# A fused attention and mixture-of-experts kernel: whole first layers ahead of the preceding unit's output layer, stationary rows in the single slots, and another order of the sums on VectorE

**Profile.** How to read it: one execution, slowest core, us unless ns; L and a number is a source line. 1 busy time by engine, 2 the same in 40 slices (tenths; PEclk the granted TensorE clock), 3 DMA queues, 4 the chain that set the end, 5 groups by cost and what they waited for, 6 DMA issues and landing times.

```text
span 924.8 us, 25806 instructions
## 1 busy us (share of the span) xinstructions
PE 760.0 (82%) x9151; PEld 635.0 (69%) x9151; DVE 558.1 (60%) x1139; ACT 409.7 (44%) x793; POOL 468.6 (51%) x624
## 2 busy tenths in 40 slices
PE   5798886778788787738789999999999988897871
PEld 4576665666566565626679999999999866776660
DVE  5988778776867675647874444444444322367773
ACT  4464555454454453222234544444444422444451
POOL 4033236574555554657619997666665422213223
PEclk9899998898989897958999999999999999999995
DMA  7433233333333322479511111222222111236655
GB/s 228 116 77 95 82 83 105 103 108 100 96 86 105 94 82 84 131 261 302 164 44 37 36 27 57 88 87 83 76 87 76 48 42 53 64 108 156 156 106 80
DMA packets 56649, 92.75 MB, mean 100 GB/s; under 512 B 7024, under 2 KB 34928, under 8 KB 56528
## 3 DMA queue, kind: packets, MB, share of 16 engines
q1 hardware_dynamic: 39136, 59.61, 22.5%
q0 software_dynamic: 11216, 23.10, 9.3%
q10 hardware_dynamic: 6176, 8.40, 2.9%
HBM read 59.07 MB, written 32.01 MB: 98 GB/s over the span
## 4 chain that ended last, share of the span: by engine, by line
PE 37%; DVE 11%; issue 4%; ACT 4%; POOL 1%; ACTq 1%; DVEq 0%; POOLq 0%
PE bank L1248 23%; PE bank L1261 12%; DVE bank L1490 2%; DVE wmax L1437 2%; PE bank L1232 1%; DVE cmb L1453 1%; DVE cmb L1457 1%; ACT xh L1304 1%; ACT gh L1288 1%; DVE stc L1461 1%; DVE xl L1497 1%; DVE gl L1483 1%; ACT ysh L1322 1%; ACT lnc L1329 1%; DVE mvc L1466 0%
## 5 line engine op out<-in xcount | busy, mean ns | idle before, releaser
L1248 PE MATMUL bank<-xh,W 128*128 128x256 f16 (+1 forms) x1792 | 298.0, 268 | 32.9 <-DVE xl L1497 32.7
L1248 PE MATMUL bank<-xl,W 128*128 128x256 f16 (+1 forms) x896 | 238.6, 267 | 0.0
L1248 PEld LDWEIGHTS bank<-xh,W 128*128 (+1 forms) x1792 | 176.1, 98 | 62.6 <-issue 20.0
L1261 PE MATMUL bank<-W,gh 128*128 (+1 forms) x824 | 141.4, 276 | 20.0 <-DVE gl L1483 20.0
L1288 ACT ACTIVATE gh<-bank 128x512 f16<-128x512 f32 x103 | 61.3, 596 | 184.8 <-DVE bank L1490 184.8
L1490 DVE SCALAR_TENSOR_TENSOR bank<-sl,w_scale,bank 128x512 f32<-128x512 f32 x103 | 77.7, 754 | 89.5 <-PE bank L1248 88.8
L1569 POOL DMA_INDIRECT yt_scratch<-ysh,dest x71 | 76.9, 1084 | 105.7 <-ACT ysh L1322 62.7
L1261 PE MATMUL bank<-W,gl 128*128 (+1 forms) x412 | 113.6, 276 | 0.0
L1483 DVE TENSOR_TENSOR gl<-bank,gh 128x512 f16<-128x512 f32 x103 | 71.3, 692 | 65.4 <-ACT gh L1288 64.7
L543 POOL DMA_INDIRECT xs_scratch<-xn_all,posi x64 | 93.0, 1454 | 27.5 <-POOL xn_all L538 12.9
L595 PE MATMUL bank<-xnT,wT 128*128 128x256 f32 x384 | 103.1, 424 | 1.9 <-ACT xnT L370 1.9
(11 more groups left out here) (191 smaller groups left out, 1263.1 us busy)
## 6 DMA issues: line engine op xcount, KB each, us to landing
W<-gate_scratch SPq DMA_DIRECT2D x64, 256.0 KB, 5.0
ysh<-yt_scratch SPq DMA_DIRECT2D x16, 512.0 KB, 3.9
xt<-xs_scratch SPq DMA_DIRECT2D x31, 260.0 KB
W<-in_L_ffn_ew_dram ACTq DMA_DIRECT2D x15, 512.0 KB, 5.8
W<-in_L_ffn_ew_dram SPq DMA_DIRECT2D x9, 512.0 KB, 7.9
x_in<-in_L_attn_x_dram SPq DMA_DIRECT2D x16, 256.0 KB, 3.2
out_dram<-x SPq DMA_DIRECT2D x16, 256.0 KB, 2.2
xT_scratch<-xn2T SPq DMA_DIRECT2D x16, 256.0 KB, 2.9
```

What stands on the lines that cost most here:

```text
L1248: last = mm(dst[n % 2][:, i * R:(i + 1) * R], W16[:, e, m, s, at:at + P], a[:, k, :], start=(k == 0 and s == 0 and a is x_h), stop=(k == K ...
L1261: last = mm(pYB[t.u % 2][:, r * D:(r + 1) * D], g[:, i, r, :], W16[:, e, 2, s, c * D:(c + 1) * D], start=(c == 0 and r == 0 and a is gh an ...
```

**Old kernel.**

| | us |
|---|---|
| time, median of 3 runs | 932.26 (928.68 to 932.85) |
| the profiled execution's own time | 926.51 |
| its span | 924.8 |
| TensorE busy (matmuls) | 760.0 (82%) |
| VectorE busy | 558.1 (60%) |
| GpSimd busy | 468.6 (51%) |
| ScalarE busy | 409.7 (44%) |
| mean granted TensorE clock | 0.934 |

**Task.**

```python
def _L0_ffn_ref(x, gate_w, ew1, ew2, ew3, sw1, sw2, sw3):
    def swiglu(x, w1, w2, w3):
        h = x @ w1
        return h * jax.nn.sigmoid(h) * (x @ w2) @ w3
    gate_out = x @ gate_w                              # 8 experts
    top_v, top_i = jax.lax.top_k(gate_out, TOP_K)      # 2 of them
    ...
    w = jnp.where(chosen, probs, 0.0)
    def one_expert(w1, w2, w3, we):
        return swiglu(x, w1, w2, w3) * we[..., None]
    out = jax.vmap(one_expert, in_axes=(0, 0, 0, 2))(ew1, ew2, ew3, w).sum(0)
    return out + swiglu(x, sw1, sw2, sw3)

x = x + _layernorm(_L0_attn_ref(_layernorm(x), Wq, Wk, Wv, Wo, Wg, bg))   # gated linear attention, 16 heads
x = x + _layernorm(_L0_ffn_ref(_layernorm(x), ...))
# x: (2, 2048, 256) float32; w1, w2: 256x512; w3: 512x256
```

**Change tried.** TensorE runs both halves of a unit's first layer and then the output layer of the preceding unit. In the single slots the rows are stationary and the weights are streamed, 512 columns to a matmul; the gated product then lies rows by hidden columns in SBUF, TensorE transposes it, and the output layer follows two units later. The largest weights are taken matrix by matrix, three in a unit, and the scales come in two groups (experts 2 to 4, 5 to 8). GpSimd scatters finished rows between its last splits. The mixes are cut into steps that stand between the unit's own steps on VectorE and begin one unit later; their last two stand behind the last unit.

```diff
+    GROUPS = ((0, 2), (2, 5), (5, 9))
+        def share_largest(eng, spread, n):
+            first, end = GROUPS[n]
+            eng.wait_ge(s_wmax, n + 1)
+            eng.dma_start(largest_d[n][:, :], wmax[:, 0, first:end]).then_inc(s_wlargest, 16)
+            eng.wait_ge(s_wlargest, 16 * (n + 1))
             eng.dma_start(spread[:, :, :].rearrange("p q e -> p (q e)"),
-                          largest_d[late].rearrange("q e -> (q e)").unsqueeze(0).broadcast_to([P, P * (end - first)]))               .then_inc(s_wall, 16)
-
+                          largest_d[n].rearrange("q e -> (q e)").unsqueeze(0).broadcast_to([P, P * (end - first)]))\
+               .then_inc(s_wall, 16)
...
+                on(store_xT, i - 4)
...
-                on(store_xT, i - 4)
...
-        spread_b = sc("spread_b", [P, P, NE - HEAD])
+        spread_b = [sc(f"spread_b{n}", [P, P, b - a]) for n, (a, b) in enumerate(GROUPS[1:])]
...
+        gg = [sc(f"gg{n}", [P, 512]) for n in range(2)]
+        MIXED = 4
+        cmb = wtmp_p[:, :, :].rearrange("p m n -> p (m n)")[:, 0:MIXED * B * D]\
+            .rearrange("p (c b d) -> p c b d", c=MIXED, b=B)
...
+        def projected(u):
+
+            return [t for t, lag in ((unit_at(u - 2), 2), (unit_at(u - 1), 1))
+                    if t is not None and lag == (2 if t.kind == "single" else 1)]
+
         LATE = C - EARLY
-        MIX0 = T0 + 2
-        MIXING = LATE - 1
-        done = [(n + 1) * C // MIXING for n in range(MIXING)]
-        mixes = {MIX0 + n: list(range(done[n - 1] if n else 0, done[n])) for n in range(MIXING)}
-        assert all(c < EARLY + u - T0 for u, cs in mixes.items() for c in cs)
-        ENDS = MIX0 + MIXING
+        MIX0, ENDS = T0 + 3, NUNIT + 2
+        alone = ENDS - 2 - MIX0
+        mixes = {u: [] for u in range(MIX0, ENDS)}
+        for c in range(C - 2):
+            mixes[MIX0 + c * alone // (C - 2)].append(c)
+        mixes[ENDS - 2], mixes[ENDS - 1] = [C - 2], [C - 1]
+        assert all(len(cs) in (1, 2) and c - EARLY + T0 + 2 <= u for u, cs in mixes.items() for c in cs)
...
-        SHARE = 4
+        SHARE = (4, 8)
...
+                for m, dst, done in ((0, pH1, "h1_done"), (1, pH2, "h2_done")):
+                    bank_free(n, m)
...
+            def bank_free(n, m):
+                if n < 2:
+                    return
+                if half_unit[n - 2].kind == "single":
+                    pe.wait_ge(T["gl_ready" if m == 0 else "gg_ready"], n - 1)
+                else:
+                    pe.wait_ge(T["silu_ready" if m == 0 else "gl_ready"], n - 1)
+
+            def hidden_rows(t, e, m):
+                n = t.half0
+                x_h, x_l = (a[t.u % 2][:, 0:KC * P].rearrange("p (k r) -> p k r", k=KC) for a in (xh, xl))
+                pe.wait_ge(T["xl_ready"], t.u + 1)
+                bank_free(n, m)
+                dst = (pH1, pH2)[m]
+                for k in range(KC):
+                    for s, a in ((0, x_h), (1, x_h), (0, x_l)):
+                        last = mm(dst[n % 2][:, :], a[:, k, :], W16[:, e, m, s, k * H:(k + 1) * H],
+                                  start=(k == 0 and s == 0 and a is x_h), stop=(k == KC - 1 and a is x_l))
+                last.then_inc(T["h1_done" if m == 0 else "h2_done"], 1)
+
+            def turn_gated(t):
+                n = t.half0
+                pe.wait_ge(T["gg_ready"], n + 1)
+                for c in range(HC):
+                    last = nc.tensor.transpose(pH1[n % 2][:, c * P:(c + 1) * P], gg[n % 2][:, c * P:(c + 1) * P],
+                                               ident[:, :])
+                last.then_inc(T["ggT_done"], 1)
...
-            before = None
-            for t in units + [None]:
+            e_of = {}
+            for u in range(NUNIT + 1):
+                t, prev, following = unit_at(u), unit_at(u - 1), unit_at(u + 1)
+                turned = prev if prev is not None and prev.kind == "single" else None
                 if t is not None:
-                    e = expert_of(pe, t)
-                    hidden(t, e, 0)
-                if before is not None:
-                    project(*before)
-                if t is None:
-                    break
-                following = unit_at(t.u + 1)
-                if following is not None and following.routed:
+                    e_of[u] = expert_of(pe, t)
+                if following is not None and following.routed and t.routed:
                     turn_x(following)
-                if t.halves == 2:
-                    hidden(t, e, 1)
-                before = (t, e)
+                if t is not None:
+                    if t.kind == "single":
+                        hidden_rows(t, e_of[u], 0)
+                    else:
+                        hidden(t, e_of[u], 0)
+                    if turned is not None:
+                        turn_gated(turned)
+                    if t.kind == "single":
+                        hidden_rows(t, e_of[u], 1)
+                    else:
+                        hidden(t, e_of[u], 1)
+                if following is not None and following.routed and not t.routed:
+                    turn_x(following)
+                for y in projected(u):
+                    project(y, e_of.pop(y.u))
...
+            e_of = {0: expert_of(act, units[0])}
             load_matrices()
             high_x(units[0])
             for u in range(ENDS):
-                t = unit_at(u)
-                if before is not None:
-                    high_g(before[0], before[0].halves - 1)
-                if t is not None:
-                    load_matrices()
-                    silu(t, 0, e)
-                    if t.halves == 2:
-                        high_g(t, 0)
-                if before is not None:
-                    rows_out(*before)
-                before = (t, e) if t is not None else None
-                following = unit_at(u + 1)
+                t, prev, following = unit_at(u), unit_at(u - 1), unit_at(u + 1)
+                for y in projected(u - 1):
+                    rows_out(y, e_of.pop(y.u))
                 if following is not None:
                     high_x(following)
-                    e_next = expert_of(act, following)
+                    e_of[u + 1] = expert_of(act, following)
                     if following.routed:
-                        tags(following, e_next)
+                        tags(following, e_of[u + 1])
+                load_matrices()
+                steps = mixes.get(u, ())
+                if t is not None:
+                    silu(t, 0, e_of[u])
+                if prev is not None and prev.kind == "single":
+                    high_g(prev, 0)
+                if steps and steps[0] > 0:
+                    normalise_rows(steps[0] - 1)
                 if t is not None and t.halves == 2:
+                    high_g(t, 0)
+                    silu(t, 1, e_of[u])
                     load_matrices()
-                    silu(t, 1, e)
-                e = e_next
-                for c in mixes.get(u, ()):
-                    if c > 0:
-                        normalise_rows(c - 1)
+                    high_g(t, 1)
+                if len(steps) == 2:
+                    normalise_rows(steps[0])
             normalise_rows(C - 1)
...
-                                apply_absolute_value=True).then_inc(s_wmax, 1)
-
-
-            beside = [units_of_experts, expert_of_slots, rows_of_slots]
-            beside += [lambda e=e: largest_of(e) for e in range(HEAD, NE)]
-            beside += [lambda: None, lambda: scales(link, dve, spread_b, HEAD, NE)]
-            beside = iter(beside)
-
-            def mix(c):
-
-                z = c % 2
+            def largest_of(e, m):
+                if m == 0:
+                    dve.wait_ge(s_w[e], 16 * 3)
+                link(V.tensor_reduce(wpart2[:, e - HEAD, m:m + 1], W[:, e, m].unsqueeze(1), AX_X, ALU.max,
+                                     apply_absolute_value=True))
+
+            def largest_of_group(n):
+                first, end = GROUPS[n]
+                V.tensor_reduce(wmax[:, 0, first:end], wpart2[:, first - HEAD:end - HEAD, :], AX_X, ALU.max)\
+                 .then_inc(s_wmax, 1)
+
+            pieces = [(e, m) for e in range(HEAD, NE) for m in range(3)]
+            first_group = 3 * (GROUPS[1][1] - GROUPS[1][0])
+            SCALES1, SCALES2 = first_group + 2, len(pieces) + 3
+
+            def beside(u, gap):
+
+                turn = 3 * u + gap - 3
+                if (u, gap) == (0, 0):
+                    units_of_experts()
+                elif (u, gap) == (0, 1):
+                    expert_of_slots()
+                elif (u, gap) == (0, 2):
+                    rows_of_slots()
+                elif turn == SCALES1:
+                    scales(link, dve, spread_b[0], 1)
+                elif turn == SCALES2:
+                    scales(link, dve, spread_b[1], 2)
+                elif 0 <= turn < SCALES2:
+                    n = turn - (turn > SCALES1)
```

(152 more changed lines are left out.)

4 lines of the change are left out of this document (1 added, 3 removed).

**After the run.** Faster: a run takes 9.7% less time than it did.

| | before | after |
|---|---|---|
| time, median, us | 930.47 (928.5 to 932.85, 4 runs) | 840.79 (839.03 to 841.67, 4 runs) |
| ratio, 95% interval | | 0.9033 (0.9001 to 0.9065) |
| span of the profiled execution | 924.8 | 839.7 |
| TensorE / VectorE busy | 760.0 / 558.1 | 730.9 / 558.1 |
| GpSimd / ScalarE busy | 468.6 / 409.7 | 468.5 / 409.6 |

The kernel is 90 us faster, where 47 were forecast. ScalarE, VectorE and GpSimd are busy as long as before; TensorE is busy 29 us less, 17.5 of them in the first phase and 12.4 in the single slots.

The account below looks back on a forecast made before the run. The prediction counted gains only where TensorE waits, as it has no gap in the pairs: 23 (single slots) + 13 (tail) + 11 (head) = 47 us off 932, so 885 us, between 866 and 908.

Parts of the forecast that it names:

- three stretches: Where TensorE waits: single slots, tail and head; forecast to save about 23, 13 and 11 us, with nothing counted for the pairs.
- The single slots: Nine slots, each waiting for the next rows' parts: 7.3 to about 4.8 us a slot, about 23 us saved.
- The tail: Late shared units, paced by VectorE: mix steps fill its waits, 10.5 to 8.9 us for eight units, about 13 us saved.
- The head: VectorE's work cut in thirds over seven units, so TensorE runs nearly without gaps there: about 11 us saved.
- The rival: 940 us: GpSimd's scatters between splits hold back late experts and TensorE stands still in the pairs; chance of slower 0.03.

**Why the prediction was wrong: the moved store was not counted.**

**The main cause was left out.** The prediction said that the change acts on three stretches in which TensorE waits, all in the second phase. The largest part of the gain, 52 of 85 us of the span, comes from a fourth: the attention phase. There the change moves one line, the store of each chunk's turned normalised rows, from the end of SyncE's step to its head. At the old place the store stood behind the wait for a later chunk's decay and behind the store of the next chunk's x1; the first one was issued 20 us after its data were ready. The rows have one buffer. ScalarE's copy of the next chunk waited for that store to land, 48.7 us in 13 chunks, and TensorE's next transposes, which use the PSUM bank that ScalarE had not emptied, waited 38.3 us. In the mean from the second copy to the thirteenth, a chunk took 24.0 us and takes 19.7 us.

Four runs show it. With the store alone put back in the changed kernel the time was 896.1 us, 55 more, and the first phase 413.7 us, as before. With the store alone moved in the kernel before it was 862.9 us, 65 less, and the first phase 357.2 us. With the store left late and a second buffer for the rows it was 869.3 us, 59 less, and the first phase 348.9 us: what cost was the reuse of the buffer, not the order of the transfers. With the store late and the single slots in their former form the first phase was again 411.5 us. In every kernel with one buffer and the late store the first phase was 411 to 414 us, and in every other one below 361.

The step that failed is therefore that the change acts on three stretches alone, all in the second phase: the first phase was put at nothing without a reason, and gave 52 us. The moved line stood in the diff, and the wait in the trace of the kernel before. The Trainium skill, page "Perfetto Trace Analysis", section "Optimization Strategy", says that a gap which repeats over a stretch on an engine that should be saturated can mean too few buffers for the next tile; this trace agrees: ScalarE waited in 13 of 16 chunks, 3.7 us in the mean, and TensorE behind it in 11. "Double-buffer for performance", in the page "Trainium Kernel Development and Optimization" of the Trainium skill, section "Best Practices", agrees too, with 869 against 928 us for a second buffer of 2 KB in each partition.

The 52 us have two parts. Before and after, the first phase as one window (us, busy PE PEld DVE ACT POOL, clock, DMA share, GB/s):

```profile
0.00:412.30 412.30, 312.18 (x5085) 246.94 (x5086) 294.49 (x676) 193.24 (x364) 200.85 (x330) 0.89 0.38 111
```

```profile
0.00:360.50 360.50, 294.68 (x5086) 236.86 (x5087) 294.93 (x675) 194.82 (x365) 200.22 (x330) 0.94 0.44 127
```

TensorE stood still for 100.1 us and then for 65.8, 34 us less, of the size of its wait of 38.3 us. The other 17.5 us are the same matmuls done in less time, at a mean granted clock of 0.94 against 0.89, so with less time at 1.2 and more at 2.4 GHz. With the store put back in the changed kernel the matmuls took 316.9 us, at 0.89 again. The clock goes with the waits, and no run separates the two.

**The single slots: right.** Forecast were 23 us, from 7.3 to 4.8 us a slot, by twelve matmuls of 0.22 us and parts made a unit earlier. Measured were 22.9 us for the single slots and the shared unit behind them (73.6 to 50.7), and 4.55 us a slot, with 0.215 us for a matmul; the output layer took 1.31 us and not 1.52. With the slots in their former form and all else changed the stretch took 61.2 us in two runs. So the new order gives 12.4 us and the streamed form 10.5, of which 1.3 are an output layer moved to the next stretch and 9.2 are saved; the second phases of the runs differ by 10.1 and 8.8 us. The Trainium skill, page "TensorE: Matmul & The Clock Gate", section "Back-to-back issue gap", gives an isolated gap of N / 2.4 + 2.5 ns, 216 for 512 columns, with which the trace agrees; the 131 ns that it gives there for a sustained stream of 512 columns differ from the 215 ns measured here in a stream, and the measurement decides.

**The tail: near in size by luck, the reason mostly off.** Forecast were 13 us, from mix steps (the adding of routed rows, for a chunk each) that fill VectorE's waits, so that each of eight units falls from 10.5 to 8.9 us; measured were 11.2, or 12.5 without the output layer moved into it. But the units hardly became cheaper. ScalarE's copies of the next rows' high part follow each other by 10.3 us before (816.06 to 887.99 us, seven units) and by 10.0 us after (744.90 to 804.68, six units: five at 10.5 with two mixes each, one at 7.1 with one), VectorE being busy 0.84 of the time against 0.77 in the windows read. The paced part is 12.1 us shorter mostly because it has one unit less in it: the mixes begin a unit later. The stretch ahead of it is 2.8 us longer and the one behind it 1.8 us shorter.

**The head: wrong.** Forecast were 11 us from cutting the largest-weight reductions in thirds, so that TensorE would run nearly without gaps. Early shared units and pairs together take 317.2 us against 316.4: no gain. With the store late in both kernels it is 318.4 us in the new order (316.7 with the slots in their former form) against 316.4, and with the store early in both 317.2 and 317.9 against 319.3, so that the new order is worth between 2 us more and 2 us less. TensorE's waits in this stretch (us in total, times, longest us), with the store late in both; xl and gl are the low parts that VectorE makes. First the kernel before:

```profile
PE bank L1248 <- DVE xl L1497: 13.1, 5, 4.7
PE bank L1261 <- DVE gl L1483: 6.2, 4, 3.6
```

And the changed kernel with the late store put back:

```profile
PE bank L1260 <- DVE gl L1564: 8.0, 9, 3.5
PE bank L1260 <- DVE xl L1581: 4.7, 1, 4.7
PE bank L1260 <- issue: 4.7, 6, 1.7
PE bank L1301 <- issue: 1.9, 2, 1.5
```

The waits for VectorE, at which the step aimed, fell from 19.3 to 12.7 us. In their place stand 6.6 us of gaps for which the profile names no releaser ("issue"), between 20 and 36 us into the second phase, while the DMA queues are busy with weights. VectorE and ScalarE stand still there too (VectorE is busy 2.0 and 1.6 of 6 us in the changed kernel, 5.4 of 6 us in the kernel before), and in a window of 6 us TensorE's granted clock is 0.50. These gaps do not come from the new order alone: with only the store moved in the kernel before they were 5.5 us, and VectorE was busy 1.5 of 6 us. The step that failed is that VectorE's reductions alone hold TensorE there; what causes the gaps is not shown. Of the waits for VectorE some are left because it sets the pace from the first pairs on, at about 9.2 us a unit, where a pair needs 8.3: a third of a reduction takes 1.21 us and every unit has three, 3.6 us, where before a unit had two whole ones of 3.34 us.

**The rival, slower at 940 us by GpSimd's scatters, which would hold back the late experts:** it did not come about. In the pairs TensorE is busy 20.0 of 20 us from 480 to 660 us, with GpSimd's scatters between its splits.

So the sum 23 + 13 + 11 came out as 22.9 + 11.2 - 0.8, 33 us, 14 short of the 47; the 52 us that were not in it covered this up and carried the time far beyond the forecast.

**What to carry to other kernels.**

A store from a single buffer is part of the loop that refills it: look where its issue stands in the issuing engine's program, and what waits stand before it, and compare the moment when the data are ready with the moment of issue. Before pricing a change, go through every hunk of its diff, the one-line moves too, and look up in the trace who waits for the tile that each touches. Where a stretch before the one in question varies in length, compare stretches of the traces and not whole times: the 10 us that the slots' new form gave in the second phase were invisible in the time of one run, whose first phase was 10 us shorter by itself. And where a wait is taken away, ask what else holds the engine in the same place.

**What the runs showed of the hardware.**

Matmuls of 128 columns, each with its own weight load, took two different times at a granted clock of 1.00. In the run with the slots in their former form (the chain of waits) the first slot was fast and later ones were not:

```profile
667.77 3.06 PE bank L1260 x48
...
679.24 4.09 PE bank L1260 x48
```

That is 64 ns each and then 85 ns each for the same instructions; the run with the former slots and the late store shows 3.06 and 4.09 us again. What limits the later ones was not tried.

In the kernel before, TensorE waits for VectorE 20 to 36 us into the second phase. In the seven other profiles it has gaps there for which no releaser is named, 5 to 7 us in all, with single matmuls in them that are up to 1.8 us apart; VectorE is held in one piece for 4.1 to 8.7 us, in five of them by something that the profile only calls remote. All this falls in the time of the weight loads; its cause stays open.
